# Output weights split without the gate in chunk 3, the gate applied to the projected rows, first scores between the last value products

**Profile.** One profiled execution on the slowest core, in us unless ns is written; L12 is line 12 of the kernel. 1 busy time (PEld: TensorE's weight loads), 2 busy tenths in 40 slices (PEclk: granted clock), 3 DMA queues, 4 the chain that ended last, 5 costly groups with the idle time before them and its releaser, 6 DMA issues.

```text
span 271.7 us, 6006 instructions; the slowest of 8 cores (263.4 to 271.7 us)
## 1 busy us (share of the span) xinstructions
PE 243.6 (90%) x2318; PEld 180.7 (67%) x2318; DVE 191.3 (70%) x396; ACT 160.6 (59%) x325; POOL 129.9 (48%) x132
## 2 busy tenths in 40 slices
PE   4699999985999989999999798999759996999991
PEld 2598789963666657666665456767637874688770
DVE  2689770474357993579999979999665377887744
ACT  5548677626934298622212759696824717987762
POOL 1042832576482073997001705369693302787760
PEclk9979999999999999999999979999959999999998
DMA  7999788857696776059798397339971000000001
GB/s 145 307 313 299 225 222 194 238 129 207 163 320 185 165 230 187 9 144 312 205 243 225 79 207 257 59 90 156 140 203 26 6 0 2 0 0 2 2 1 77
DMA packets 31119, 40.58 MB, mean 149 GB/s; under 512 B 3313, under 2 KB 19953, under 8 KB 31090
## 3 DMA queue, kind: packets, MB, share of 16 engines
q1 hardware_dynamic: 26816, 32.81, 46.8%
q10 hardware_dynamic: 4274, 7.38, 9.6%
HBM read 34.92 MB, written 5.27 MB: 148 GB/s over the span
## 4 chain that ended last, share of the span: by engine, by line
PE 35%; DVE 24%; ACT 12%; issue 9%; POOL 9%; DMA 8%; SPq 1%; POOLq 0%; ACTq 0%; DVEq 0%
PE bank L1287 12%; PE bank L1404 8%; DMA q_parts<-parts 6%; POOL gsum L603 6%; DVE banks_mx L978 5%; DVE max_part L983 3%; ACT prob L792 3%; DMA xs<-in_x 2%; POOL w_lo_v L565 2%; DVE banks_tp L978 2%; PE banks_mx L1308 2%; DVE packed_sb L1007 2%; PE bank L1381 2%; PE banks_tp L1228 2%; DVE parts L964 2%
## 5 line engine op out<-in xcount | busy, mean ns | idle before, releaser
L792 ACT ACTIVATE prob<-bank 128x480 f32<-128x480 f32 (+2 forms) x40 | 19.3, 535 | 18.5 <-PE bank L1381 18.4
L523 POOL TENSOR_TENSOR mod_late<-mod_late,c_keep 128x512 f32<-128x512 f32 x16 | 20.0, 1281 | 20.0 <-DMA mod_late<-in_wmod 20.0
L983 DVE TENSOR_REDUCE max_part<-banks_mx 128x2 f32<-128x1024 f32 x14 | 17.1, 1223 | 16.3 <-PE banks_mx L1308 16.3
L689 ACT ACTIVATE parts<-bank,bias_col 128x512 f16<-128x512 f32 (+1 forms) x20 | 12.8, 642 | 26.4 <-PE bank L1270 20.5
L964 DVE SCALAR_TENSOR_TENSOR parts<-bank,bias_col,parts 128x512 f16<-128x512 f32 (+1 forms) x20 | 13.8, 691 | 20.1 <-ACT parts L689 20.1
L514 POOL TENSOR_TENSOR w_dn<-packed_sb,down_scale 128x512 fp32r<-128x512 f16 x18 | 20.7, 1170 | 14.8 <-DVE packed_sb L1024 13.3
L1176 DVE SCALAR_TENSOR_TENSOR gu<-bank,sc,gu 128x256 f32<-128x256 f32 x44 | 19.7, 481 | 6.6 <-ACT gu L825 6.4
L697 ACT COPY v<-bank 128x512 f32<-128x512 f32 x16 | 9.4, 586 | 23.9 <-PE bank L1287 23.9
L825 ACT ACTIVATE gu<-bank,sc 128x256 f32<-128x256 f32 x44 | 19.0, 471 | 5.2 <-PE bank L1458 5.1
L1456 PE MATMUL bank<-h_hi,w_gu_sb 128*128 128x256 f16 x88 | 20.1, 274 | 1.8 <-DVE h_lo L1171 1.2
L1404 PE MATMUL bank<-prob,v 128*32 128x16 f32 (+15 forms) x512 | 20.8, 299 | 0.0
(11 more groups left out here) (182 smaller groups left out, 679.5 us busy)
## 6 DMA issues: line engine op xcount, KB each, us to landing
k_st<-k_parts SPq DMA_DIRECT2D x48, 128.0 KB, 3.6
packed_sb<-in_packed_gu SPq DMA_DIRECT2D x16, 352.0 KB, 5.1
k_parts<-parts SPq DMA_DIRECT2D x16, 256.0 KB, 4.2
mod_late<-in_wmod ACTq DMA_DIRECT2D x4, 1024.0 KB, 8.7
xs<-in_x ACTq DMA_DIRECT2D x3, 1024.0 KB, 12.1
packed_sb<-in_packed_dn SPq DMA_DIRECT2D x11, 256.0 KB, 5.2
down_scale<-down_parts SPq DMA_DIRECT2D x9, 256.0 KB, 8.2
w_stage<-in_w_qkv SPq DMA_DIRECT2D x2, 1024.0 KB, 15.2
```

The lines of the kernel that those rows point to most:

```text
L523: nc.gpsimd.tensor_tensor(mod_late[n % 2][:, f, :], mod_late[n % 2][:, f, :], c_keep[:, :], ALU.mult)\
L792: nc.scalar.activation(prob[:, u % SLOTS, j, 0:seen_in(ms)], sc_ps[i % SB_BANKS][:, 0:seen_in(ms)], ACT.Exp, scale=HD ** -0.5).then_inc(pr ...
L983: nc.vector.reduce_max(max_part[:, h - 1:h + 1, b], (mxs, tps)[MAX_BANKS[n] // 2][:, :, :], X)\
```

**Timings so far.**

| what | value |
|---|---|
| time, median of 3 runs (lowest, highest) | 273.08 us (271.02, 275.48) |
| the profiled execution's time | 273.51 us |
| its span, slowest core (all cores) | 271.7 us (263.4 to 271.7) |
| granted TensorE clock, mean of each core | 0.963 to 0.989 |
| busy: PE / PE weight load / DVE / ACT / POOL | 90 / 67 / 70 / 59 / 48 % |
| chain that ended last: PE / DVE / ACT / issue / POOL / DMA | 35 / 24 / 12 / 9 / 9 / 8 % |
| VectorE busy, 140 to 160 us | 4.90, 4.87, 4.90 and 4.93 of each 5 us |
| TensorE busy, 150 to 155 and 155 to 160 us | 3.60 and 4.20 of 5 us |
| TensorE busy, 196 to 200 us, slowest core (cores 0, 1) | 0.27 of 4 us (3.18, 4.00) |
| granted clock 198 to 204 us, slowest core (cores 0, 1) | 0.50 (1.00, 1.00) |
| scale rows of the down weights, issue to landing | 256 KB each, 9 of 11 loads: 8.2 us |
| packed down weights, issue to landing | 256 KB each: 5.2 us |

**Reference program.**

```python
mod = (_silu(c) @ wmod).reshape(1, 6, 1, -1)       # sa, ca, ga, sb, cb, gb
ga = (2 * (ga >= 0) - 1) * jnp.maximum(jnp.abs(ga), 0.25)     # gb likewise
h = _layernorm(x) * (1 + ca) + sa
x = x + ga * (attn(h @ w_qkv + b_qkv) @ w_out + b_out)
h = _layernorm(x) * (1 + cb) + sb
gate, up = split(h @ dequant_fp4(gate_up).T)
y = (silu(gate) * up) @ dequant_fp4(down).T
x = x + gb * y / sqrt(mean(y * y) + 1e-6)
```

**Patch.** The output weights are loaded one chunk earlier (before chunk 3's keys are stacked) and split into halves without the gate: the high half on ScalarE among chunk 3's values, the low half on GpSimd behind the last chunk's input halves. The gate multiplies the projected rows on VectorE instead, before they are added to `x1`. The scores of steps 0 and 1 are computed between the products of the last value tile, the copy of that tile is moved to step 2, and the three slots of the probabilities are taken in the order 0, 2, 1. The high and low scales of one row of groups lie side by side in memory, so that a row of a scale load is one run of 2 KB where it was two of 1 KB. The bias row is loaded later.

```diff
+    SLOT_OF = [(0, 2, 1)[u % SLOTS] for u in range(len(STEPS))]
+    SOON = 2
...
-    GATE_OUT_AT = range(1, 1 + KT)
-    HIGH_OUT_AT = range(3, 3 + KT)
-    LOW_OUT_AT = range(4, 4 + KT)
...
+        dn_split = at("dn_split", "gab", 0, [IT, 2, D], F16)
+        gated_out = at("gated_out", "w_kv", 16384, [P, RT, D])
...
                 if e == NE - 2:
                     sp.wait_ge(dn_halved, 2)
-                    sp.dma_start(io["down_parts"].rearrange("l (p c) -> p l c", c=DSC), dn_split[:, :, :]).then_inc(dn_stored, 16)
-                    sp.dma_start(gab[:, :], io["b_out"].partition_broadcast(P)).then_inc(b_loaded, 16)
+                    sp.dma_start(io["down_parts"], dn_split[:, :, :]).then_inc(dn_stored, 16)
+                    sp.wait_ge(tp_done, (NE - 1) * KT)
+                    sp.dma_start(wo_stage[:, :, :], io["w_out"].rearrange("k p d -> p k d")).then_inc(wo_loaded, 16)
                 if e == NE - 1:
                     sp.wait_ge(mods_ready, 6)
                     for n in range(RING):
                         load_piece(n)
-                    sp.wait_ge(tp_done, NE * KT)
-                    sp.dma_start(wo_stage[:, :, :], io["w_out"].rearrange("k p d -> p k d")).then_inc(wo_loaded, 16)
+                    sp.wait_ge(dn_stored, 16)
+                    sp.dma_start(gab[:, :], io["b_out"].partition_broadcast(P)).then_inc(b_loaded, 16)
...
-                sp.dma_start(down_scale[d % SCALES][:, :, :], io["down_parts"][:, d * D:(d + 1) * D].partition_broadcast(P))\
+                sp.dma_start(down_scale[d % SCALES][:, :, :], io["down_parts"][d].partition_broadcast(P))\
...
-            def gate_out_weights(k):
-                if k == 0:
-                    pool.wait_ge(wo_loaded, 16)
-                    pool.wait_ge(gates_placed, 2)
-                nc.gpsimd.tensor_tensor(wo_stage[:, k, :], wo_stage[:, k, :], gate_rows[:, 0, :], ALU.mult).then_inc(wo_gated, 1)
...
             pool.wait_ge(h_lo_done, (NE - 1) * KT)
+            for k in range(KT):
+                low_out_weights(k)
+            pool.wait_ge(wo_lo_done, KT)
             for h in range(H):
                 constant_row(h)
...
+            def high_out_weights(k):
+                if k == 0:
+                    act.wait_ge(wo_loaded, 16)
+                    act.wait_ge(tp_done, NE * KT)
+                nc.scalar.activation(wo_hi[:, k, :], wo_stage[:, k, :], ACT.Copy).then_inc(wo_hi_done, 1)
...
+                    if (e, n) == (NE - 1, TC - 2):
+                        place_rows(0)
                     if (e, n) == (NE - 1, TC - 1):
-                        place_rows(0)
+                        continue
...
+                    if e == NE - 2 and n >= TC - 2:
+                        high_out_weights(2 * n - 4)
+                        high_out_weights(2 * n - 3)
-                    if (e, n) == (NE - 1, 2):
+                    if (e, n) == (NE - 1, 0):
                         keep_gates()
...
+                if u == SOON:
+                    copy_values(NE - 1, TC - 1)
...
-                        if u in HIGH_OUT_AT:
-                            k = HIGH_OUT_AT.index(u)
-                            act.wait_ge(wo_gated, k + 1)
-                            nc.scalar.activation(wo_hi[:, k, :], wo_stage[:, k, :], ACT.Copy).then_inc(wo_hi_done, 1)
...
-                nc.vector.tensor_tensor(x1[:, t, :], x1[:, t, :], out_ps[t][:, :], ALU.add).then_inc(x1_done, 1)
+                nc.vector.tensor_tensor(gated_out[:, t, :], out_ps[t][:, :], gate_rows[:, 0, :], ALU.mult).then_inc(out_gated, 1)
+                dve.wait_ge(out_gated, t + 1)
+                nc.vector.tensor_tensor(x1[:, t, :], x1[:, t, :], gated_out[:, t, :], ALU.add).then_inc(x1_done, 1)
...
-                    if (e, n, f) == (NE - 1, TC - 1, 1):
+                    if (e, n, f) == (NE - 1, TC - 2, 2):
                         turn_maxima(0)
+                    if (e, n) == (NE - 1, TC - 1) and f in (1, 2):
+                        scores(f - 1, range(HG))
+                        maxima(late_unit(f - 1))
...
-                    if (e, n) == (NE - 1, 1):
+                    if (e, n) == (NE - 1, 0):
                         gates_to_rows(0)
                         gates_to_rows(1)
...
-                    if u == 0:
-                        pe.wait_ge(v_evac, ST)
+                    if u in (0, SOON):
+                        pe.wait_ge(v_evac, ST if u else ST - 1)
...
-                scores(u, range(HG))
-                maxima(late_unit(u))
+                if u >= SOON:
+                    scores(u, range(HG))
+                    maxima(late_unit(u))
```

More of the change, by code:

```diff
@@ L107, in adaln_rows @@
     assert n == NPIECE and NEARLY * PW <= 2 * KT * D * 2
-    GATE_OUT_AT = range(1, 1 + KT)
-    HIGH_OUT_AT = range(3, 3 + KT)
-    LOW_OUT_AT = range(4, 4 + KT)
     GAB_AT = PLACES - 1
-    DSC = IT * D // P
     GU_UNITS = [(n, s, kp) for n in range(IT) for s in range(2) for kp in range(KT // 2)]
@@ L182, in adaln_rows @@
         y_lo = at("y_lo", "w_q", 22528, [P, KT, R], F32R)
-        wo_stage = at("wo_stage", "x", 0, [P, KT, D])
-        wo_hi = at("wo_hi", "x", 8192, [P, KT, D], F32R)
+        wo_stage = at("wo_stage", "x", 8192, [P, KT, D])
+        wo_hi = at("wo_hi", "x", 0, [P, KT, D], F32R)
         wo_lo = at("wo_lo", "ht", 0, [P, KT, D], F32R)
@@ L190, in adaln_rows @@
         gab = at("gab_sb", "gab", 0, [P, D])
+        dn_split = at("dn_split", "gab", 0, [IT, 2, D], F16)
         packed = at("packed_sb", "late", 0, [P, RING, PW], I32)
         w_dn = at("w_dn", "keys", 0, [P, IT, 2, D], F32R)
[L194 to L197, removed]
+        xn = at("xn", "x", 8192, [P, RT, D])
+        ht2 = at("ht2", "x", 12288, [P, KT, R])
+        h2_hi = at("h2_hi", "x", 0, [P, KT, R], F16)
+        h2_lo = at("h2_lo", "x", 2048, [P, KT, R], F16)
         gu = at("gu", "w_kv", 0, [P, 2, 2, 2, R])
@@ L241, in adaln_rows @@
         rms = small("rms", [P, 2, RT])
-        dn_split = small("dn_split", [P, 2, DSC], F16)
         sc_gu = sc[:, :].rearrange("p (o k) -> p o k", k=KT)
@@ L302, in adaln_rows @@
         down_hi_done = sem("down_hi_done")
-        wo_loaded, wo_gated, wo_hi_done, wo_lo_done = sem("wo_loaded"), sem("wo_gated"), sem("wo_hi_done"), sem("wo_lo_done")
+        wo_loaded, wo_hi_done, wo_lo_done = sem("wo_loaded"), sem("wo_hi_done"), sem("wo_lo_done")
         b_loaded, gab_done, x1_loaded, bias_added = sem("b_loaded"), sem("gab_done"), sem("x1_loaded"), sem("bias_added")
         sc_done = sem("sc_done")
-        prod_ready, x1_done = sem("prod_ready"), sem("x1_done")
+        prod_ready, x1_done, out_gated = sem("prod_ready"), sem("x1_done"), sem("out_gated")
         stats2_done, mv2_done, sd2_done, rstd2_done = sem("stats2_done"), sem("mv2_done"), sem("sd2_done"), sem("rstd2_done")
@@ L459, in load_scale @@
             def load_scale(d):
-                if d == 0:
-                    sp.wait_ge(dn_stored, 16)
                 if d == SCALES - 1:
@@ L579, in _ @@
                         scale_down(n - NGU)
[L580 to L583, removed]
                 if u == GAB_AT + 1:
@@ L729, in _ @@
             act.dma_start(sc16[:, :], io["scales"]).then_inc(tables_loaded, 16)
-            act.dma_start(dn_split[:, 1, :], io["down_scales"].rearrange("(p c) -> p c", c=DSC)).then_inc(dn_loaded, 16)
+            act.dma_start(dn_split[:, 1, :], io["down_scales"].rearrange("(n d) -> n d", d=D)).then_inc(dn_loaded, 16)
             act.wait_ge(bias_loaded, 16)
@@ L791, in _ @@
                         act.wait_ge(sums_done, u - SLOTS + 1)
-                    nc.scalar.activation(prob[:, u % SLOTS, j, 0:seen_in(ms)], sc_ps[i % SB_BANKS][:, 0:seen_in(ms)],
+                    nc.scalar.activation(prob[:, SLOT_OF[u], j, 0:seen_in(ms)], sc_ps[i % SB_BANKS][:, 0:seen_in(ms)],
                                          ACT.Exp, scale=HD ** -0.5).then_inc(prob_ready, 1)
@@ L1109, in cut @@
                     at0, w = part_of(ms, m, 0).start, R - 2 * m * RK
-                    blk = prob[:, u % SLOTS, :, at0:at0 + 2 * w].rearrange("p j (b r) -> p j b r", b=2)[:, :, :, 0:RK]
+                    blk = prob[:, SLOT_OF[u], :, at0:at0 + 2 * w].rearrange("p j (b r) -> p j b r", b=2)[:, :, :, 0:RK]
                     nc.vector.tensor_tensor(blk, blk, cap, ALU.min).then_inc(prob_cut, 1)
@@ L1274, in project, with scores @@
                 last.then_inc(qk_ready, 1)
+            def scores(u, heads):
+                g, ms = STEPS[u]
+                if u % PLACES == 0 and 0 in heads:
+                    pe.wait_ge(rows_placed, HG * (g + 1))
+                    if g == 0:
+                        pe.wait_ge(stack_rows_set, H)
+                        pe.wait_ge(gates_placed, 2)
+                        pe.wait_ge(qk_lo_done, NE * KT)
+                for j in heads:
+                    i, h = u * HG + j, g * HG + j
+                    if i >= SB_BANKS:
+                        pe.wait_ge(prob_ready, i - SB_BANKS + 1)
```

(11 more changed lines are left out.)

**Outcome.** The edit saved 0.57% of the run time.

| | before | after |
|---|---|---|
| time, median of 20 runs each, one job | 272.74 us | 271.24 us |
| ratio (95% interval) | | 0.9943 [0.9917, 0.9969] |
| time and ratio on a second chip (B) | 271.24 us | 269.23 us, 0.9917 [0.9878, 0.9956] |
| span of the profiled execution, slowest core | 271.7 us | 270.4 us |
| mean span of the eight cores | 267.99 us | 266.13 us |

What follows compares the result with a forecast made beforehand. VectorE was taken to bound the slowest core around the first attention steps, with TensorE waiting. Terms -2.05 - 1.0 - 0.5 - 2.0 + 1.4 = -4.15 us gave 269.0 us from 273.08, range 265.2 to 273.2 us.

Steps and rivals of the forecast that it cites:

- The gate products on GpSimd hold VectorE: Around the first attention steps: without GpSimd's four gate products, two overlapping VectorE decoding operations shorten, giving back up to 2.05 us.
- The halves leave the attention steps: Attention steps: four ScalarE splits, one on the chain with 0.63 us, and GpSimd's low halves leave; 1.0 us gained together.
- Early scores: Behind the last values: they fill TensorE's gap, but VectorE's cut and maxima still set the first weighted sums; 0.5 us gained.
- Scale rows as one run: Late in attention: half as many descriptors on full DMA engines save 2.0 us of TensorE's 3.98 us stall; least certain term.
- The second pass on the rows: Closing chain: each of two row tiles gets a second VectorE pass over 512 columns, 2 x 0.70 = 1.4 us added.
- The way named to the other side: Stall moves, earlier output-weight loading delays last keys, TensorE bounds after first steps; only 1.4 us stays, about 274.5 us.

**Why the prediction was wrong: the halves were not free in chunk 3.**

The forecast was 4.15 us less; the measurement is 1.5 us less (272.74 to 271.24 us, ratio 0.9943 [0.9917, 0.9969]), and 2.0 us less on a second chip. The main cause of the small gain: moving the halves of the output weights into chunk 3 put GpSimd's work, their low halves and the 16 memsets of constant rows queued behind them, onto the stretch where VectorE decodes and sets the pace. With the ungated halves back in the attention steps and all else as changed, the stretch from the first decoding operation to the first weighted product (probabilities times values) fell from 33.59 to 31.26 us, and the kernel took 266.97 us beside 269.23 us on the same chip. Below, "decoding stretch" is that stretch, "weighted stretch" the one from there to the last weighted product, "closing stretch" the one from there to the first feed-forward product; each is a mean of eight cores. The forecast's steps one by one:

**The gate products on GpSimd hold VectorE (forecast -2.05 us): right, but paid back in the same stretch.** They held two decoding operations at 1.60 and 1.48 us that take 0.50 and 0.53 us otherwise. Without them, and with the halves in the steps, the decoding stretch is 33.79 - 31.26 = 2.53 us shorter than before. With the gate products put back into a kernel that has the early scores as well, the one core whose clock stayed up took 33.28 us there, 2.02 us more than 31.26; the other seven took 33.8 to 35.2 us. In the change as made the stretch is only 0.20 us shorter than before: the decoding operation that masks the words took 1.24 us four times while memsets ran until 144.8 us. This is what the Trainium skill's page "SBUF — State Buffer", section "Who interferes with whom", says of a tensor_scalar in its two-port mode beside GpSimd: one shared pair of ports, held for a whole instruction. No trace names the mode, but what they show agrees: the operation grew by 0.71 us, less than the 1.04 us of one memset, and the reduction beside it, which by the page needs no shared port, stayed at 1.21 us.

**The halves leave the attention steps (forecast -1.0 us): the step that failed, with the wrong sign.** I priced what they cost where they were, 0.63 us of ScalarE on the chain, and took their new place as free. Leaving the steps was worth 53.31 - 53.07 = 0.24 us of the weighted stretch. In chunk 3 they cost 33.59 - 31.26 = 2.33 us. Putting the memsets ahead of the low halves gave back 1.13 us of it. The other 1.20 us fit the two operations that the low halves then still hold, at 0.79 and 1.50 us instead of 0.57 and 0.53 us. GpSimd's queue is in order, so the halves' wait for ScalarE moved the start of the memsets: on the slowest core before they began at 111.26 us, 12.8 us ahead of the first decoding operation, after at 126.24 us, 1.6 us ahead of it.

**Early scores (forecast -0.5 us): no gain shown.** With the first scores alone put back behind the last value product, the weighted stretch took 53.30 us, 0.2 to 0.3 us more, all of it on two cores whose clock fell; the decoding stretch stayed. With the scale rows as two runs as well it took 52.78 us, no more than the changed kernel's 53.07 us on the same chip. That they fill a gap of TensorE is not shown: in the 12 us ahead of the first weighted product it idled for 1.3 us with them and for 1.1 us without.

**Scale rows as one run (forecast -2.0 us, half of the stall): the mechanism given, the number of descriptors, is not settled.** The pauses did vanish: none over 0.64 us on the 16 cores traced of the changed kernel, up to 4.30 us before. But with two runs put back alone, pauses of over 1 us stood on only two of eight cores and the weighted stretch took 1.0 us more; with two runs, late scores and only the output weights' part in place there were none; and with one run there were some: 1.55 to 2.11 us on three cores with the gate products back, and 1.43 and 1.39 us on one core with only the gate left out. Neither form of the rows decides alone. There is one trace of each of these kernels, on three chips, and the kernel before itself had such pauses on six cores in one trace and on two in another. What ends the pauses is clearer and stands in the last section.

**The second pass on the rows (forecast +1.4 us): right as far as it went.** The closing stretch grew from 10.88 to 12.40 us, and without the pass it was 10.88 us again. Left out of the sum was TensorE's clock behind it: the longer idle time was followed by a granted clock of 0.50 at the start of the feed-forward layer on 32 of 56 cores in the seven traces with the pass, on 2 of 32 in the four without it. On 19 of the 32 the rest of the kernel from the first feed-forward product then took 43.7 to 44.4 us instead of 42.8; on the others it cost that stretch little or nothing. The windows of two cores of the changed kernel (stretch, then busy time and count of PE, PEld, DVE, ACT and POOL, then granted clock, DMA share and GB/s):

```profile
220.00:225.00 5.00, 4.44 (x21) 2.24 (x20) 3.38 (x9) 3.02 (x7) 1.94 (x3) 0.50 0.02 3
```

```profile
220.00:225.00 5.00, 2.87 (x20) 1.61 (x18) 3.69 (x11) 3.99 (x7) 1.36 (x2) 1.00 0.01 3
```

The first is core 0, whose rest took 44.38 us, the second core 3, whose rest took 42.91 us.

**A gain that I did not count: the clock behind the values.** Before, the granted clock fell to 0.50 (1.2 GHz) for 3.4 or 6.8 us at 150 to 160 us on all eight cores, in traces from two chips, and I priced nothing. The windows of the slowest core before, columns as above:

```profile
150.00:155.00 5.00, 3.60 (x24) 1.89 (x22) 4.90 (x14) 4.75 (x13) 4.37 (x4) 1.00 0.36 80
155.00:160.00 5.00, 4.20 (x44) 2.41 (x48) 4.93 (x12) 1.96 (x4) 0.00 (x0) 0.69 0.86 177
```

After, it fell on none of 16. With the output weights' part alone it fell on none of eight, with that part alone undone on seven of eight, and with the ungated halves in the steps on none of eight. So it goes with the gate products (whether the later load of the weights, which comes back with them, has a share was not tested apart): they hold VectorE, TensorE waits for it, and its clock falls 0.1 to 3.7 us ahead of the first weighted product. In the 12 us ahead of that product TensorE idled for 1.8 to 2.4 us before and for 1.3 us after. They are not the only way there, as the clock also fell on two of eight cores with only the scores put back. On cores without a long pause the weighted stretch took 53.6 to 55.3 us before and 53.0 us on the quickest cores with the ungated halves in the steps, so some 0.6 to 2.3 us there go with the low clock. Together with the pauses this made the weighted stretch 2.2 to 4.1 us shorter, where 3.5 us were forecast for reasons that were partly others: that the sum came out near is luck. It is luck as well that the kernel with the halves back in the steps, 4.3 us below the kernel before on its chip, comes so near the 4.15 us forecast.

The way named to the other side, a stall that only moves and late keys, is not seen: the first decoding operation came 0.44 us later in the mean in the first pair of traces, where it differs by 6 us between the cores of one trace, and 0.06 us earlier between two traces from further chips.

**What to carry to other kernels.**

When work moves off a busy stretch, price it at its new place, and with it everything queued behind it on the same engine: here 6.2 us of waits on an idle GpSimd and 5.0 us of low halves pushed 16 memsets that had held one decoding operation some 11 us down, onto four. Look for short operations of VectorE that double beside GpSimd work (0.53 to 1.24 us here), and let GpSimd rest where VectorE sets the pace. A gap in TensorE's work costs its length and can cost a lower clock in what follows, here up to 1.6 us on a core; count both when a pass is added to a closing chain or a gap is closed.

**What the runs showed of the hardware.**

TensorE's pauses late in attention end behind the arrival of a block of instructions. On the slowest core before, TensorE stopped at 195.4 us and resumed at 199.73 us, with no releaser (timeline):

```profile
194.72 0.71 PE L1404 MATMUL bank<-prob,ones 128*32 128x208 f32 x24
199.73 1.01 PE L1381 MATMUL bank<-q_st,k_st 100*128 100x256 f16 x4 [4.30 <-issue]
```

The DMA queues of that core (queue, kind, packets, MB, share of 16 engines), first from 193 to 197 us, then from 197 to 199 us:

```profile
q1 hardware_dynamic: 633, 0.77, 101.2%
```

```profile
q1 hardware_dynamic: 365, 0.49, 79.1%
q8 instruction: 1, 0.02, 2.9%
```

The engines were full with data, and the one instruction packet of the stretch landed at 198.2 us. In all nine traces of experiments and the two first ones, 18 pauses of over 1 us stand among the attention steps, and every one ends 1.3 to 1.7 us after a 16 KB instruction packet has landed. That TensorE waits for these instructions is inferred from this fixed lag. That the fetch was late because the data loads filled the engines is argued from the shares and the landing times of scale loads on the slowest core (8.2, 7.2, 6.3 and 6.2 us in the four traces with pauses on two or more cores, 4.1 to 4.9 us in the seven others), not shown. The Trainium skill's page "Runtime: NRT & Kernel Launch", section "Instruction fetch mechanics", has the refill in blocks of 16 KiB and calls its cost mostly hidden. The size agrees with these packets. "Mostly" agrees too, as each core's trace has 18 packets of this size and kind, and on the slowest core before one of them was followed by a pause of over 1 us; where the cost is not hidden, it was up to 4.3 us.
